# Two transformer layers with routed experts: results weighed by TensorE, rows of DRAM numbered by partition, gathers four ahead

## The chip, the core and the metric

The kernel runs on one core of one Trainium2 chip. The metric is the device time of one execution in microseconds (us). Before the change three runs took 934.81, 938.86 and 944.33 us, a median of 938.86. Engines are named as the profile names them: PE (TensorE), DVE (VectorE), ACT (ScalarE), POOL (GpSimd) and SP (SyncE, which only issues transfers here).

## The reference

The input X is 4 batches of 1024 tokens, 128 numbers each, in float32. Two layers follow one another, each an attention and then a mixture of experts, both added to X after a layer norm. Layer 0 has plain attention with rotary positions; layer 1 adds up three gated branches (compressed blocks, 64 chosen tokens, windows of 32). In the experts of each layer every token goes to the two of eight experts with the largest router values:

```
combine = zeros((T, E)).at[arange(T)[:, None], top_i].add(top_p)      # two weights a token
d = einsum('tei,eih->teh', silu(x @ Wg) * (x @ Wu), Wd)               # 352 hidden units in layer 0, 512 in layer 1
expert_out = einsum('te,teh->th', combine, d)                         # the weighted sum
```

Layer 0 adds a shared expert of 176 hidden units. In layer 1 the weights are softmax values over the experts that are close enough to the largest.

## The kernel before, in words

The 32 tiles of 128 tokens are two groups of 16 tiles (`GT`). A token of a group is row p of tile i. For each of the four pairs (layer, group) the routing computes, for both choices of each token, a place in a list sorted by expert, padded to 39 tiles (`EXPERT_TILES`) of 128 places. `tables` (L1621) turns this into two lists of indices: `token_at`, the row of `rows` in DRAM that a place takes, and `home_at`, the row of `home` in DRAM that its result goes to.

The expert loop handles tile after tile. POOL gathers 128 rows into one of four buffers `tile_x` (L640), PE transposes them (L784), multiplies by the expert's two weight matrices (L799; `weights_mem`, four buffers, loaded by SP in `tile_weights`), ACT applies the activation (L1214), DVE multiplies (L1455), PE multiplies by the third matrix (L791), ACT or DVE copies the result (L1203, L497), and POOL scatters it to `home` (L660). In a step s POOL first gathers tile s+3, then waits for the result of tile s-1 and scatters it.

When all tiles of a group have come home, SP's `results` (L534) loads them in four chunks c of four tiles, two choices k each: eight loads of 256 KB, in `normedT` for chunks 0 and 1, in `routed` for 2 and 3 (together `back`). `combine` adds weight times result to X. In three of the four cases DVE does three of four tiles by one fused operation each (L1786), and for the fourth ACT weighs (L1393) and POOL adds (L704). For layer 1's group 0 DVE does it all, beside the first expert tiles of group 1. Each `combined[c]` counts the chunk as added.

Every engine has its own program, written out as Python functions of the same names. What is executed beside what is fixed by `SECTIONS` and `STEPS`: while one group's attention and routing go on, the other group's expert steps are inserted at named places ("sum0", "routing11"), a number of steps at each, the same places on every engine. The order is: layer 0 attention of group 0 alone; layer 0 attention of group 1 beside the experts (0, 0); layer 1 attention of group 0 beside the experts (0, 1); layer 1 attention of group 1 beside the experts (1, 0); the experts (1, 1) alone (`experts_alone`), and the last results and stores. Layer 1's attention begins with the sum of the results ("start", "sum0" to "sum3"), then the layer norm: DVE's statistics (L1473), the variance step on POOL (`deviation`, L670 and L671), the normalised tiles (L1498), transposes (L856) and products (L864).

In the expert loop beside others PE's banks are 4 to 7, so banks 0 to 3 belong to the attention and the routing. `attention_mem` is carved up anew by each layer's attention; parts of it are free while the results are summed.

## Time and profile before

| | |
|---|---|
| runs | 934.81, 938.86, 944.33 us; median 938.86 |
| profiled execution | 941.67 us, span 939.6 us, mean granted clock 0.942 |
| PE products busy | 781.7 us, 83% of the span |
| DVE, ACT, POOL busy | 525.9, 339.7, 410.5 us |
| moved by DMA | 114.19 MB, 122 GB/s in the mean |

The span is what the profiler saw of one execution; the execution's own time is 2.07 us more. Busy shares are means over stages that differ: the stage of the last experts has PE busy nearly all the time, the seams between stages hardly. Shares of POOL leave out the time in which it issues a transfer only where the profile says so; here the indirect transfers (gathers and scatters) are listed as instructions of POOL with their durations.

### The profile page before, as it was taken

The numbers are of one execution on the slowest core, as the hardware profiler recorded it, in microseconds if no ns is written. First come the engines' busy times: TensorE is split into PE (matmuls) and PEld (weight loads), VectorE is DVE, ScalarE is ACT, GpSimd is POOL, SyncE is SP. The second block draws the span as 40 slices with busy tenths as digits, with TensorE's granted clock in tenths as the row PEclk, the third lists the DMA queues.
The fourth block names the chain that finished last, engine by engine and source line by source line (L and its number), as shares of the span: only waits on it lengthen the run. The fifth ranks groups of instructions, "written<-read, shape, count | busy, mean of one in ns | idle before, by whom it ended". The sixth has DMA issues, their size and how long they took to land.

```text
span 939.6 us, 17564 instructions
## 1 busy us (share of the span) xinstructions
PE 781.7 (83%) x5680; PEld 686.8 (73%) x5681; DVE 525.9 (56%) x1520; ACT 339.7 (36%) x757; POOL 410.5 (44%) x407
## 2 busy tenths in 40 slices
PE   4999977998998899689878775398898799799990
PEld 2676745885888798576778775378898788799990
DVE  4556667744654644266743648867456556644443
ACT  2324523452434333144454333235464342112221
POOL 2102120104426464376524662446247556466752
PEclk9999999999999999899899998599999999899995
DMA  8000012002325454741224455323246565787755
GB/s 296 1 1 1 1 45 61 8 24 64 94 77 152 144 158 117 244 140 52 85 63 120 122 140 150 91 60 118 83 131 201 159 207 183 243 257 233 238 158 140
DMA packets 89820, 114.19 MB, mean 122 GB/s; under 512 B 10896, under 2 KB 64016, under 8 KB 89360
## 3 DMA queue, kind: packets, MB, share of 16 engines
q1 hardware_dynamic: 79760, 92.75, 32.5%
q0 software_dynamic: 9984, 20.47, 7.9%
q8 instruction: 43, 0.70, 0.3%
q14 instruction: 33, 0.27, 0.1%
HBM read 96.66 MB, written 16.52 MB: 120 GB/s over the span
## 4 chain that ended last, share of the span: by engine, by line
PE 60%; DVE 17%; DMA 8%; ACT 5%; POOL 4%; issue 4%; SPq 1%; DVEq 0%; POOLq 0%; ACTq 0%
PE PS L799 18%; PE PS L791 8%; PE PS L917 5%; PE PS L893 5%; PE PS L906 3%; DMA tile_x<-rows,token_at 3%; PE PS L864 3%; PE PS L930 3%; PE PS L965 2%; DMA home<-tile_y,home_at 2%; DMA normedT<-home 2%; DVE stats L1473 2%; POOL rstd L671 2%; POOL home L660 2%; DVE X L1786 1%
## 5 line engine op out<-in xcount | busy, mean ns | idle before, releaser
L799 PE MATMUL PS<-tile_xT,weights_mem 128*128 128x128 f32 x2184 | 294.4, 281 | 26.2 <-DVE hidT L1455 10.5
L799 PEld LDWEIGHTS PS<-tile_xT,weights_mem 128*128 128x128 f32 x2184 | 275.2, 197 | 35.5 <-issue 14.6
L660 POOL DMA_INDIRECT home<-tile_y,home_at x156 | 158.1, 1013 | 236.8 <-ACT tile_y L1203 182.0
L640 POOL DMA_INDIRECT tile_x<-rows,token_at x156 | 158.2, 1014 | 120.9 <-DVE home_at L1632 55.1
L1455 DVE TENSOR_TENSOR hidT<-act_g,PS 128x512 f32<-128x512 f32 (+1 forms) x140 | 87.2, 623 | 122.8 <-PE PS L799 94.5
L791 PE MATMUL PS<-expert_mem,hidT 128*128 x1092 | 153.3, 281 | 2.5 <-ACT tile_y L1203 1.1
L791 PEld LDWEIGHTS PS<-expert_mem,hidT 128*128 128x128 f32 x1092 | 137.7, 196 | 6.2 <-issue 5.3
L1214 ACT ACTIVATE act_g<-PS 128x512 f32<-128x512 f32 (+1 forms) x140 | 76.8, 549 | 173.7 <-PE PS L799 173.1
L1203 ACT ACTIVATE tile_y<-PS 128x128 f32<-128x128 f32 x117 | 32.5, 278 | 120.3 <-PE PS L791 117.9
L1203 ACT ACTIVATE attention_mem<-PS 128x512 f32<-128x512 f32 (+4 forms) x62 | 38.0, 621 | 87.6 <-PE PS L906 48.5
L917 PEld LDWEIGHTS PS<-attention_mem 128*128 128x128 f32 x512 | 61.9, 196 | 7.3 <-issue 5.4
L917 PE MATMUL PS<-attention_mem 128*128 128x128 f32 x512 | 64.2, 280 | 2.6 <-issue 1.7
L893 PE MATMUL PS<-attention_mem 128*128 128x512 f32 x128 | 62.2, 612 | 4.8 <-ACT attention_mem L1203 4.8
L784 PE MATMUL PS<-con_sb,tile_x 128*128 128x128 f32 x156 | 44.4, 285 | 18.5 <-DMA tile_x<-rows,token_at 18.3
L1638 DVE TENSOR_REDUCE neg_max<-PS 128x1 f32<-128x1024 f32 x32 | 39.1, 1222 | 33.9 <-PE PS L893 33.8
L629 POOL TENSOR_TENSOR attention_mem<-attention_mem 128x512 f32<-128x512 f32 x16 | 20.2, 1266 | 67.3 <-DVE attention_mem L1648 67.3
L1252 ACT ACTIVATE attention_mem<-PS,neg_max 128x1024 f32<-128x1024 f32 x32 | 35.6, 1111 | 31.4 <-DVE neg_max L1638 31.2
L906 PEld LDWEIGHTS PS<-con_sb,attention_mem 128*128 128x128 f32 x256 | 29.6, 144 | 22.7 <-ACT attention_mem L1252 14.0
L486 DVE COPY tile_xT<-PS 128x128 f32<-128x128 f32 x39 | 11.3, 289 | 59.4 <-PE PS L784 59.4
L906 PE MATMUL PS<-con_sb,attention_mem 128*128 128x128 f32 x256 | 34.7, 280 | 10.1 <-ACT attention_mem L1252 7.6
L893 PEld LDWEIGHTS PS<-attention_mem 128*128 128x128 f32 x128 | 22.6, 196 | 22.4 <-issue 20.5
L784 PEld LDWEIGHTS PS<-con_sb,tile_x 128*128 128x128 f32 x156 | 22.8, 146 | 21.5 <-DMA tile_x<-rows,token_at 19.5
(245 smaller groups left out, 1085.9 us busy)
## 6 DMA issues: line engine op xcount, KB each, us to landing
weights_mem<-in_wg SPq DMA_DIRECT2D x78, 256.0 KB
weights_mem<-in_wu SPq DMA_DIRECT2D x78, 256.0 KB
weights_mem<-in_wg SPq DMA_DIRECT2D x78, 176.0 KB
weights_mem<-in_wu SPq DMA_DIRECT2D x78, 176.0 KB
rows<-routed SPq DMA_DIRECT2D x4, 1024.0 KB, 5.8
normedT<-home SPq DMA_DIRECT2D x16, 256.0 KB, 4.1
routed<-home SPq DMA_DIRECT2D x16, 256.0 KB, 5.1
tile_x<-rows,token_at POOLq DMA_INDIRECT x156
```

Source lines behind the costliest of these rows:

```text
L640: pool.indirect_dma_start(tile_x[:, t % X_BUFS, :], None, rows[l][g], bass.IndirectOffsetOnAxis(ap=token_at[:, n % 2, t:t + 1], axis=0)).t ...
L660: pool.indirect_dma_start(home[l][g], bass.IndirectOffsetOnAxis(ap=home_at[:, n % 2, t:t + 1], axis=0), tile_y[:, t % Y_BUFS, :], None).th ...
L784: nc.tensor.transpose(bank(tile_banks(alone, t % 2)[2], 0, P), tile_x[:, t % X_BUFS, 0:DIM], ident).then_inc(tileT_ready, 1)
L791: mm = nc.tensor.matmul(bank(tile_banks(alone, t % 2)[3], DIM, 2 * DIM), hidT[0:size, t % 2, j * P:(j + 1) * P], w_down[l][0:size, bass.ds ...
L799: mm = nc.tensor.matmul(bank(tile_banks(alone, c % 2)[m], j * P, (j + 1) * P), weights_mem[:, c % W_BUFS, m, j * P:(j + 1) * P], tile_xT[: ...
L893: mm = nc.tensor.matmul(bank(2 * (t % 2) * alone + hf), qT[:, t * P:(t + 1) * P], kT[:, hf * BANK:(hf + 1) * BANK], start=True, stop=True)
L906: mm = nc.tensor.transpose(bank((4 if alone else 2) + k // 4, (k % 4) * P, (k % 4 + 1) * P), probs[:, t % 2, k * P:(k + 1) * P], ident)
L917: mm = nc.tensor.matmul(bank(6 + t % 2 if alone else 2, 0, DIM), probsT[:, t % 2, k * P:(k + 1) * P], vo[:, k, :], start=(k == 0), stop=(k ...
L1203: return nc.scalar.activation(to, of, ACT.Copy)
L1214: done = nc.scalar.activation(act_g[:, c % 2, 0:ffn], of, ACT.Silu)
L1455: vec.tensor_tensor(h, g_sb, bank(up_bank, 0, ffn), ALU.mult).then_inc(hid_done, 1)
L1638: vec.tensor_reduce(neg_max[:, t % 2:t % 2 + 1], PS[:, s:s + 2, :].rearrange("p a n -> p (a n)"), X_AXIS, ALU.max, negate=True).then_inc(m ...
```

## The change

There are four parts. First, the weighted sums: ACT writes diagonal matrices of 128 by 128 with the weights of one tile and one choice (`diagonals`, a copy of the identity with a scale for each partition), 96 in all for three pairs; PE multiplies each by the tile of results and sums both choices in a bank (`weighed_results`, 8 products a chunk); DVE adds a chunk of 512 columns from the bank to X with one operation. The diagonals of (0, 0) are written during the routing of (0, 1), from its step 11 on, those of (0, 1) during the routing of (1, 0), steps 12 to 15, those of (1, 1) during the first expert tiles that run alone. Chunks use the banks 0, 1, 2, 2. For (1, 0) DVE still does all (`combine_alone`). ACT's weighing and POOL's additions are gone.

Second, a token's row in `rows` and `home` is 16p+i instead of 128i+p, so that a partition's 16 rows lie together: the store of 1 MB writes 8 KB runs and a load of results reads 2 KB runs, where all were 512 B. `tables` and the constant `padding` follow; `tables` has one operation more.

Third, POOL starts a group with four gathers instead of three, and in step s scatters tile s-1 first and gathers tile s+4 then.

Fourth, the loads of (1, 0)'s results are issued chunk by chunk, two loads ahead of each of the steps 1 to 4 of the experts (1, 1), instead of all eight ahead of step 1's weights.

```
-                sp.dma_start(rows[l][g].rearrange("(i p) d -> p i d", p=P), routed[:]).then_inc(rows_stored, 16)
+                sp.dma_start(rows[l][g].rearrange("(p i) d -> p i d", p=P), routed[:]).then_inc(rows_stored, 16)
...
-                        row = SLOTS + k * GTOK + c * HOME_TILES * P
-                        sp.dma_start(back[c][:, k], home[l][g][row:row + HOME_TILES * P, :].rearrange("(i p) d -> p i d", p=P)
-                                     ).then_inc(home_loaded[c], 16)
+                        row = SLOTS + k * GTOK
+                        choice = home[l][g][row:row + GTOK, :].rearrange("(p i) d -> p i d", p=P)
+                        sp.dma_start(back[c][:, k], choice[:, c * HOME_TILES:(c + 1) * HOME_TILES, :]).then_inc(home_loaded[c], 16)
...
-            results(1, 0)
             for s in range(-1, EXPERT_TILES):
+                if 1 <= s <= GT // HOME_TILES:
+                    results(1, 0, [s - 1])
                 step(1, 1, s)
...
-                for t in range(X_BUFS - 1):
+                for t in range(X_BUFS):
                     gather(l, g, t)
...
-                if s >= 0 and s + X_BUFS - 1 < EXPERT_TILES:
-                    gather(l, g, s + X_BUFS - 1)
                 if s >= 1:
                     t = s - 1
                     pool.wait_ge(down_done, before + t + 1)
                     pool.indirect_dma_start(home[l][g], bass.IndirectOffsetOnAxis(ap=home_at[:, n % 2, t:t + 1], axis=0),
                                             tile_y[:, t % Y_BUFS, :], None).then_inc(tile_sent[t % Y_BUFS], 16)
+                if s >= 0 and s + X_BUFS < EXPERT_TILES:
+                    gather(l, g, s + X_BUFS)
...
+            def weighed_results(l, g, of):
+
+                for c in of:
+                    n = sums_before(l, g) + c
+                    pe.wait_ge(home_loaded[c], 16 * 2 * (GROUPS * l + g + 1))
+                    pe.wait_ge(diagonals_made, 2 * HOME_TILES * (n + 1))
+                    if c == 3:
+                        pe.wait_ge(combined[2], 2 * (GROUPS * l + g + 1))
+                    for i in range(HOME_TILES):
+                        for k in range(2):
+                            mm = nc.tensor.matmul(bank(sum_bank(c), i * P, (i + 1) * P), diagonal[c][:, k, i, :], back[c][:, k, i, :],
+                                                  start=(k == 0), stop=(k == 1))
+                    mm.then_inc(weighed_sum, 1)
...
             def layer1_attention(g, tiles):
-                tiles("start", "sum0", "sum1", "sum2")
+                tiles("start")
+                pe.wait_ge(sh_added, GTOK // SH_TOKENS * GROUPS)
+                for c in range(GT // HOME_TILES):
+                    weighed_results(0, g, (c,))
+                    if c < 3:
+                        tiles(f"sum{c}")
...
+            def diagonals(l, g, of):
+
+                for c in of:
+                    act.wait_ge(weights_made, GROUPS * l + g + 1)
+                    for k in range(2):
+                        for i in range(HOME_TILES):
+                            t = c * HOME_TILES + i
+                            nc.scalar.activation(diagonal[c][:, k, i, :], ident, ACT.Copy, scale=weight[:, g, k, t:t + 1]).then_inc(diagonals_made, 1)
...
+                if (l, g) == (0, 1) and k >= 11:
+                    diagonals(0, 0, (k - 11,))
+                elif (l, g) == (1, 0) and 12 <= k < 16:
+                    diagonals(0, 1, (k - 12,))
...
+            experts_alone(act, step, 1, 1, tiles, lambda c: diagonals(1, 1, range(max(0, c - LOOP_FROM + chunks_of), c - LOOP_FROM + chunks_of + 1)))
...
+                    part = X[:, g * GT + c * HOME_TILES:g * GT + (c + 1) * HOME_TILES, :]
+                    dve.wait_ge(weighed_sum, sums_before(l, g) + c + 1)
+                    vec.tensor_tensor(part, bank(sum_bank(c)).rearrange("p (i d) -> p i d", d=DIM), part, ALU.add).then_inc(combined[c], 2)
```

## Rows read from the trace of the kernel before

**Rows 1.** Windows by stage: start:end and length in us, busy time, clock, DMA, GB/s

```profile
core 0: us, PE busy (x) PEld busy (x) DVE busy (x) ACT busy (x) POOL busy (x), PEclk, DMA share, GB/s
...
580.00:612.00 32.00, 10.17 (x69) 8.62 (x68) 27.86 (x123) 7.96 (x19) 12.72 (x18) 0.57 0.39 108
...
824.00:917.00 93.00, 91.61 (x807) 90.27 (x806) 38.31 (x98) 19.10 (x32) 60.72 (x64) 1.00 0.73 219
```

**Rows 2.** Waits of PE, 470:580 and 680:792: us in total, times, longest

```profile
PE PS L784 <- DMA tile_x<-rows,token_at: 7.6, 3, 2.7
...
PE PS L784 <- DMA tile_x<-rows,token_at: 6.6, 5, 2.8
```

**Rows 3.** Timeline of POOL: start us, us, operation, [idle before <- releaser]

```profile
519.73 0.98 POOL L660 DMA_INDIRECT home<-tile_y,home_at  x1 [2.46 <-ACT tile_y L1203]
522.64 0.24 POOL L670 TENSOR_SCALAR rstd<-mean_var 128x8 f32<-128x8 f32 x1 [1.94 <-DVE mean_var L1479]
...
524.84 1.11 POOL L640 DMA_INDIRECT tile_x<-rows,token_at  x1 [0.19 <-issue]
526.25 1.00 POOL L660 DMA_INDIRECT home<-tile_y,home_at  x1 [0.30 <-issue]
...
542.09 0.24 POOL L670 TENSOR_SCALAR rstd<-mean_var 128x8 f32<-128x8 f32 x1 [1.66 <-DVE mean_var L1479]
...
730.25 1.10 POOL L640 DMA_INDIRECT tile_x<-rows,token_at  x1 [0.20 <-issue]
```

**Rows 4.** Timeline at the seam into the experts (1, 1), several engines

```profile
800.51 2.10 SPq L547 DMA_DIRECT2D normedT<-home  x4
...
806.79 0.35 SPq L563 DMA_DIRECT2D weights_mem<-in_wg  x1
...
812.83 3.78 PE L799 MATMUL PS<-tile_xT,weights_mem 128*128 128x128 f32 x16 [5.94 <-DMA weights_mem<-in_wu]
...
818.02 2.31 DVE L1786 SCALAR_TENSOR_TENSOR X<-routed,weight,X 128x128 f32<-128x128 f32 x8
...
821.24 2.31 DVE L1786 SCALAR_TENSOR_TENSOR X<-routed,weight,X 128x128 f32<-128x128 f32 x8
```

**Rows 5.** Chain of waits, steady tiles of the last stage: start us, us, what

```profile
909.63 1.79 PE PS L799 x16
912.42 1.79 PE PS L799 x16
```

**Rows 6.** Timeline of the last results, several engines

```profile
919.36 2.03 SPq L547 DMA_DIRECT2D normedT<-home  x4
...
928.27 4.44 DVE L1786 SCALAR_TENSOR_TENSOR X<-routed,weight,X 128x128 f32<-128x128 f32 x12
...
929.64 0.69 ACT L1393 ACTIVATE routed<-routed,weight 128x128 f32<-128x128 f32 x2 [0.93 <-DMA routed<-home]
```

**Rows 7.** Timeline of ACT and DVE at the seam into layer 1, group 1

```profile
589.71 0.69 ACT L1393 ACTIVATE normedT<-normedT,weight 128x128 f32<-128x128 f32 x2 [8.97 <-DMA normedT<-home]
...
592.25 2.13 DVE L1786 SCALAR_TENSOR_TENSOR X<-normedT,weight,X 128x128 f32<-128x128 f32 x6 [0.42 <-DMA normedT<-home]
...
601.53 1.78 DVE L1786 SCALAR_TENSOR_TENSOR X<-routed,weight,X 128x128 f32<-128x128 f32 x6
...
605.85 0.20 DVE L1626 SCALAR_TENSOR_TENSOR number_at<-PS,number_at 128x39 f32<-128x39 f32 x1
```

**Rows 8.** Timeline of SP and PE at the seam into layer 1, group 0

```profile
378.88 0.42 SPq L592 DMA_DIRECT2D expert_mem<-in_wd  x1
...
395.72 1.62 PE L799 MATMUL PS<-tile_xT,weights_mem 128*128 128x128 f32 x6 [3.45 <-ACT tile_xT L1203]
```

**Rows 9.** Timeline: a DVE operation on 512 columns of a bank, four scaled ACT copies

```profile
385.35 0.69 DVE L1689 TENSOR_TENSOR attention_mem<-attention_mem,PS 128x512 f32<-128x512 f32 x1 [1.93 <-ACT attention_mem L1299]
...
402.64 1.27 ACT L1393 ACTIVATE routed<-routed,weight 128x128 f32<-128x128 f32 x4
```

**Rows 10.** Windows of 2 us in which loads ran: 512 B results, then weights

```profile
921.00:923.00 2.00, 0.00 (x0) 0.00 (x0) 0.00 (x0) 0.00 (x0) 0.00 (x0) 0.50 1.05 305
810.00:812.00 2.00, 0.00 (x0) 0.00 (x0) 0.15 (x1) 0.00 (x0) 0.73 (x1) 0.50 1.05 377
```

**Rows 11.** The page's DMA queues: packets, MB, share of sixteen engines' span

```profile
q0 software_dynamic: 9984, 20.47, 7.9%
```

107 lines of the change are left out of this document (45 added, 62 removed).

## The prediction

> **What bounds the kernel now.** I read the windows by stage first. From 824 to 917 us, when the last group's expert tiles run alone, the matrix engine (PE) is busy 91.6 of 93.0 us; from 580 to 612 us only 10.2 of 32, at a granted clock of 0.57 [rows 1]. So the expert tiles are PE's own work, and time is lost at the seams, where results come home from DRAM. Next, PE's waits by releaser: between 470 and 580 us PE stood 7.6 us for gathered tiles in three places, between 680 and 792 us 6.6 us in five [rows 2]. POOL's timeline says why: a variance step (two short operations) stands in its queue ahead of the gather, as the one from 522.64 us stands ahead of the gather at 524.84 us [rows 3]. Then the seam into the last group: eight result loads go out from 800.51 us, the next tile's weights only at 806.79 us, and PE waits 5.94 us for them and runs the first tile at half clock, 3.78 us for sixteen products [rows 4] against 1.79 later [rows 5]. Last the end of the kernel [rows 6] and the two seams into layer 1 [rows 7, 8].
>
> **The change, part by part.** The sum is made against the profiled execution, 941.67 us (span 939.6 and 2.07 around it); the median of the three runs, 938.86, is 2.8 lower.
>
> *Gathers.* In POOL's order the gather of tile t follows the scatter of tile t-5, before and after. Nothing changes in a steady run of tiles; a gather comes earlier only where POOL has something else between two steps. All of the 14.2 us [rows 2] is the upper bound. The lower one is 0, since POOL is nearly full there: a scatter or gather takes 0.98 to 1.1 and 0.30 between them [rows 3], 1.28 a piece, two a tile. What is gained is one piece moved into POOL's idle time. Before 522.64 us POOL idled 1.94, which holds a piece: 1.3 gained. The variance step at 542.09 has an idle 1.66 before it [rows 3] too, and the stall behind it is freed for some 1.7: 3.0 in the first stretch. In the second, the gather at 730.25 us [rows 3] moves ahead of its variance step by about 2.3; with a little idle time elsewhere I take 2.5. Queued behind the moved gather is now that variance step, up to 1.28 later; the vector engine (DVE) waits for it, but mostly after a tile's product that it must do anyway. Gain 5.5.
>
> *The seam at 800 us.* Two loads now precede each tile's weights instead of eight. Four took 2.10 us [rows 4], so the weights that went out at 806.79 go out some 4 us earlier, after taking off 1.28 for the fourth first gather, which POOL issues ahead of the old group's last scatters. Lost now: 5.94 waiting, and 2.0 by half clock (3.78 less 1.79; the levels are 1.2 and 2.4 GHz), 7.9; that is the upper bound. What is late next is DVE: with a chunk's eight additions (2.31) its step is 3.22, from 818.02 to 821.24 us [rows 4], against 2.79 a tile (909.63 to 912.42) [rows 5]. Four such steps cost 1.7; two of them pay 0.8 of that today. The fourth gather costs 0.4 of its 1.28, as tile 4 isn't due at once. ACT's eight diagonal copies, 2.55 by four in 1.27 [rows 9], leave 0.67 of a step for the tile's one activation; without DVE's longer step as cover they would cost a few tenths each. DMA, last: 4.2 MB of results and weights and 0.5 MB of tiles take 15.4 us at 305 GB/s and 12.5 at 377 [rows 10]; at the slower rate the fourth tile's weights are 2.3 late, and I charge half, 1.1. 7.9 - 0.9 - 0.4 - 1.1 makes 5.5 (lower bound 3).
>
> *Result loads.* Runs of 512 B become runs of 2 KB. The 512-byte results moved at 305 GB/s (921 to 923 us), the weights, 2 KB runs, at 377 [rows 10]: 2 MB take 5.6 us instead of 6.9. "DMA: Bandwidth & Descriptors" of the Trainium skill, "Why small descriptors are slow (HBM only)", has a fixed overhead of about three cycles a packet, by which an estimate for the two sizes gives a factor of 1.13 and not the rows' 1.24; the tail would then gain 0.5 us less.
>
> *Tail.* Loads go out from 919.36, the last chunk lands at 929.64, and DVE, 4.44 for the last two chunks from 928.27, ends at 932.7 [rows 6]. After: the last chunk lands near 927, but PE must multiply, 8 products in 1.9 at half clock (half of 3.78 [rows 4]) or 0.9 at full [rows 5]; DVE adds 512 columns in 0.69 [rows 9]; and chunk 3 waits for chunk 2's addition, as they share a bank. From chunk 2's landing at 926: 1.9 + 0.7 + 1.9 + 0.7 and 0.3 between give 931.5, gain 1.2; at full clock 929.5, gain 3.2. I take 2.0.
>
> *Seam at 585 us.* Chunk 1's additions began at 592.25 and took 2.13 [rows 7]; it lands some 1.5 earlier, then come 1.9 of products, 0.7 of addition and a wait: 0.6 lost, 0.9 gained. In the second half chunk 3's additions, 1.78 [rows 7], become 0.69: 1.1 more. ACT's 10 us of diagonals lie in its idle 8.97 before 589.71 [rows 7] and the loads' time. One more table operation on DVE, 0.20 as its neighbour [rows 7], goes off. Gain 1.8, bounds 0.5 to 3.
>
> *Seam at 386 us.* Here PE has tiles to do, and now waits for the results itself, with the second group's tiles queued behind. It waited 3.45 there before, for a copy behind ACT's weighing [rows 8]. PE gets 1.9 and three times 0.9 more, 4.6; DVE gets back twice 1.1, the loads 0.8. Eight diagonal copies ahead of group 0's last tile hold back its scatter by about 2, uncovered; the 2 MB weight load issued at 378.88 [rows 8], behind which the results land anyway, hides most. Cost 1.0, bounds from 4.5 lost to 1.5 gained. The other tables: 0.3 lost in all. Row numbers of partition and tile swapped in stores and POOL's additions gone I cost at nothing: no wait ended on them.
>
> Sum: 5.5 + 5.5 + 2.0 + 1.8 - 1.0 - 0.3 = 13.5; 941.67 becomes 928.2, and a median like the one shown 925.4, say 926.
>
> **Rivals.** *POOL stays full.* The gathers, whose order against the scatters is unchanged, come no earlier where it counts, four ahead in name only (here the change would not do what it says), and the seam at 386 us costs its 4.5. That leaves 5.5 + 2.0 + 1.8 - 4.5 - 0.3 = 4.5, 934 by the median. For it: the unbroken 0.30 gaps between POOL's pieces; against it: the idle 1.94 and 1.66 [rows 3]. Chance 0.27.
>
> *All stalls go*: gathers 14.2, the 800 us seam 7.9, the tail 3.2, the others as before: 25.8 of gain, 913. POOL's fullness and DVE's longer steps speak against it. Chance 0.10.
>
> *Slower: scattered rows.* A token's row is now 16p+i instead of 128i+p, so neighbours in a gather or scatter lie 8 KB apart, where they lay 512 B or a few times that. If such rows collide in DRAM, each transfer of POOL's queue takes longer. That queue took 7.9% of sixteen engines' span [rows 11] for 312 transfers: 0.24 us each, 0.48 a tile. In the lone stage DMA was busy 0.73 of the time [rows 1], 2.04 of each 2.79; it becomes the bound once these transfers take 2.6 times as long. At four times a tile takes 3.46, 0.67 more over 33 tiles: 22 lost, 8.5 more than the sum gains, 947 by the median. Against it: layer 1's weight rows lie 16 KB apart, and moved at 377 GB/s [rows 10]. The page named above, "Latency and other measured facts", reports half the rate at large power-of-two row pitches and infers such collisions; its pitches start at 512 KiB, and no row here has one. Chance 0.06.
>
> **How the numbers follow.** The forecast has 0.57: 926, with 919 to 932 from its bounds. The range over all cases, 914 to 936, leaves out the slower rival and the far ends. About 1% (9.4 us) is what a measurement of this kernel can tell from no change; its runs spread from 934.8 to 944.3. The forecast is under 929.5 in four fifths of its cases, 0.46; with the second rival and a few of the first's, faster has 0.59, same 0.33, slower 0.08.
>
> **What would show it.** Gathers: PE's waits for tile_x near 528, 547 and 734 us gone and a shorter one near 533; if they remain with POOL gapless, the first rival. The seam at 800: no tile at half clock, weights issued between result loads, steps of 3.2 while DVE sums. Tail: DVE's last addition some 11.3 us after the first load's issue instead of 13.3. Seam at 386: PE waiting for chunk 0. Scattered rows: POOL's queue well above 7.9%. I am wrong if the waits at the seams end on ACT's copies or on PE's clock, which I gave a few tenths.

## The result, and the profile after

The kernel after took 937.81 us, the median of 20 runs (929.76 to 942.92), beside 945.34 for the kernel before in 20 runs (934.81 to 948.79). The ratio is 0.9926, with a 95% interval of 0.9903 to 0.9948: 7.0 us of gain, 0.74%, where 13.5 were forecast. The 937.8 lies 1.8 us above the range of 914 to 936. Of the 11.8 us between forecast and result about half is the baseline: the three runs shown had a median 6.5 us below that of the 20. The rest is the gain, half as large as the sum said.

The profiled execution took 935.84 us, its span is 934.0. From its page, the span, the busy times and POOL's queue:

```profile
span 934.0 us, 17953 instructions
...
PE 807.5 (86%) x5872; PEld 710.1 (76%) x5873; DVE 512.3 (55%) x1464; ACT 359.3 (38%) x829; POOL 395.6 (42%) x383
...
q0 software_dynamic: 9984, 20.47, 8.0%
```

The work moved as the change says: PE has 26 us more than before, DVE 14 and POOL 15 less, ACT 20 more. POOL's queue stands at 8.0%, against 7.9% [rows 11], so in that queue the rows that are now scattered in DRAM cost nothing that can be seen. For the loads of results this is different, as `no_rows` shows below.

Where the 5.6 us between the two spans lie is read from POOL's timelines: with the starts of its gathers and scatters as marks, both kernels fall into the same stretches (times in us, worked out from those starts; a seam runs from a scatter of the old group's last tiles to one of the new group's first). Each column is one execution, and with unchanged code such a stretch can differ by several us from profile to profile (last section), so a row counts for as much as the experiments bear out.

| stretch | before | after | change | forecast |
|---|---|---|---|---|
| start to the first gather (unchanged code) | 184.08 | 185.66 | +1.6 | 0 |
| layer 0, group 1's attention and routing | 188.26 | 189.02 | +0.8 | 0 |
| seam at 386 | 53.94 | 53.45 | -0.5 | +1.0 |
| layer norm of layer 1, group 0, variance step | 11.33 | 14.83 | +3.5 | 0 |
| rest of that attention: gathers, first stretch | 38.86 | 35.50 | -3.4 | -3.0 |
| seam at 585 | 50.16 | 49.40 | -0.8 | -1.8 |
| layer 1, group 1: gathers, second stretch | 95.66 | 92.96 | -2.7 | -2.5 |
| seam at 800 | 44.32 | 39.73 | -4.6 | -5.5 |
| tail | 22.62 | 21.42 | -1.2 | -2.0 |
| all that is left | | | +1.7 | +0.3 |

The two gather stretches and the seam at 800 came out near their size. One large row, 3.5 us lost at a variance step, has no term in the sum at all, and at the other three seams the reasons are others than those given, as the experiments show.

At the two places where PE waited for gathered tiles [rows 2] the waits after are (PE's waits, 470 to 580, then 680 to 792: total, times, longest):

```profile
PE PS L777 <- DMA tile_x<-rows,token_at: 4.0, 5, 2.2
...
PE PS L777 <- DMA tile_x<-rows,token_at: 3.5, 2, 3.0
```

They fell from 7.6 to 4.0 and from 6.6 to 3.5. Of the waits that the forecast named, those near 528, 547 and 734 us are gone or under 1 us, and the one near 533 is left with 2.25 of its 2.39; a wait of 3.00 at 719.08 stands about where there were two, of 1.51 and 1.34. The windows that answer to [rows 1] at the seams at 585 and 800:

```profile
580.00:612.00 32.00, 19.30 (x143) 17.73 (x141) 20.91 (x95) 13.96 (x44) 7.74 (x8) 0.79 0.40 123
...
786.00:824.00 38.00, 34.01 (x288) 32.38 (x287) 23.05 (x76) 17.82 (x50) 21.82 (x23) 1.00 0.79 250
```

At 585 PE is busy nearly twice as long as in [rows 1] and the clock is 0.79 instead of 0.57, yet the seam gave 0.8 us: the added products are PE's own work on the path. At 800 the clock stays at full. In the timeline of that seam, several engines:

```profile
800.32 0.81 SPq L561 DMA_DIRECT2D normedT<-home  x2
...
801.88 0.34 SPq L576 DMA_DIRECT2D weights_mem<-in_wg  x1
...
807.39 2.02 PE L792 MATMUL PS<-tile_xT,weights_mem 128*128 128x128 f32 x16
808.47 2.31 DVE L1808 SCALAR_TENSOR_TENSOR X<-normedT,weight,X 128x128 f32<-128x128 f32 x8 [0.38 <-DMA normedT<-home]
...
815.81 2.05 PE L792 MATMUL PS<-tile_xT,weights_mem 128*128 128x128 f32 x16 [0.88 <-DVE tile_xT L498]
```

The weights go out 1.56 us after the first results instead of 6.28 [rows 4], the tile that ran at half clock in 3.78 takes 2.02. Late next are DVE, as forecast, for which PE waits 0.88, and the gathered tiles: in the window from 786 to 824 PE waits 1.5 us for them in two places, where the forecast had charged 0.4.

### The profile page after: what moved, and what is told of

Read it like the earlier page. It is cut to its first block, busy times and chain, and to the rows that moved or that the text cites. A ratio compares the mean times of both kernels' runs of the same rounds, so it can differ in the third digit from the quotient of the medians.

```text
span 934.0 us, 17953 instructions
## 1 busy us (share of the span) xinstructions
PE 807.5 (86%) x5872; PEld 710.1 (76%) x5873; DVE 512.3 (55%) x1464; ACT 359.3 (38%) x829; POOL 395.6 (42%) x383
## 4 chain that ended last, share of the span: by engine, by line
PE 62%; DVE 17%; POOL 5%; DMA 5%; ACT 5%; issue 5%; SPq 1%; DVEq 0%; POOLq 0%; ACTq 0%
PE PS L792 17%; PE PS L784 8%; PE PS L900 6%; PE PS L924 5%; PE PS L913 3%; PE PS L937 3%; DMA tile_x<-rows,token_at 3%; PE PS L871 3%; PE PS L972 3%; PE PS L864 3%; POOL home L672 2%; POOL rstd L685 2%; PE PS L981 2%; DVE hidT L1468 1%; PE PS L777 1%
## 5 line engine op out<-in xcount | busy, mean ns | idle before, releaser
L792 PE MATMUL PS<-tile_xT,weights_mem 128*128 128x128 f32 x2184 | 290.5, 279 | 17.0 <-DVE hidT L1468 8.2
L792 PEld LDWEIGHTS PS<-tile_xT,weights_mem 128*128 128x128 f32 x2184 | 271.6, 195 | 26.3 <-issue 13.9
L654 POOL DMA_INDIRECT tile_x<-rows,token_at x156 | 154.4, 990 | 129.5 <-DVE home_at L1647 57.4
L784 PEld LDWEIGHTS PS<-expert_mem,hidT 128*128 128x128 f32 x1092 | 135.8, 194 | 8.6 <-issue 7.2
L900 PE MATMUL PS<-attention_mem 128*128 128x512 f32 x128 | 65.0, 636 | 4.8 <-ACT attention_mem L1216 4.8
L498 DVE COPY tile_xT<-PS 128x128 f32<-128x128 f32 x39 | 11.3, 289 | 53.2 <-PE PS L777 51.6
L1216 ACT ACTIVATE tile_xT<-PS 128x128 f32<-128x128 f32 x117 | 31.9, 272 | 7.7 <-PE PS L777 7.5
```

The lines of the kernel that those rows point to most:

```text
L654: pool.indirect_dma_start(tile_x[:, t % X_BUFS, :], None, rows[l][g], bass.IndirectOffsetOnAxis(ap=token_at[:, n % 2, t:t + 1], axis=0)).t ...
L784: mm = nc.tensor.matmul(bank(tile_banks(alone, t % 2)[3], DIM, 2 * DIM), hidT[0:size, t % 2, j * P:(j + 1) * P], w_down[l][0:size, bass.ds ...
L792: mm = nc.tensor.matmul(bank(tile_banks(alone, c % 2)[m], j * P, (j + 1) * P), weights_mem[:, c % W_BUFS, m, j * P:(j + 1) * P], tile_xT[: ...
L900: mm = nc.tensor.matmul(bank(2 * (t % 2) * alone + hf), qT[:, t * P:(t + 1) * P], kT[:, hf * BANK:(hf + 1) * BANK], start=True, stop=True)
L1216: return nc.scalar.activation(to, of, ACT.Copy)
```

## The experiments

Each ratio is against runs of the kernel before made beside it on the same chip, with its 95% interval. A difference of under 0.004 between two kernels is within what these intervals allow. Unless the text says otherwise, a kernel is the one after with the edit shown.

### The parts undone, one by one and together

`no_gathers`:

```
-                for t in range(X_BUFS): gather(l, g, t)
+                for t in range(X_BUFS - 1): gather(l, g, t)
...
+                gather(l, g, s + X_BUFS - 1)        # ahead of step s's scatter
-                gather(l, g, s + X_BUFS)            # behind it
```

> The changed kernel with POOL's order as it was before the change: the gather of tile s+3 ahead of the scatter of tile s-1, three gathers ahead of a group. Theory A (the gathers gained what was forecast, and took part of it back elsewhere): the waits for tile_x between 470 and 580 us and between 680 and 792 us return, 3.4 and 2.5 us by the drift between the two traces, while the variance step at 423 us comes 1.28 us earlier again and the transposes behind it run at full clock (2.6 us); in sum 2 to 4.6 us slower than the changed kernel, that is 3 to 5.5 us under the kernel before. Rival B (POOL stays full, the gathers gain nothing): within 1 us of the changed kernel, 7.5 us under the kernel before, with the waits for tile_x unchanged.

`no_chunks`:

```
+            results(1, 0)
             for s in range(-1, EXPERT_TILES):
-                if 1 <= s <= GT // HOME_TILES:
-                    results(1, 0, [s - 1])
```

> The changed kernel with all eight result loads of group (1,0) issued ahead of the next weights, as before the change. Theory A: the stall on weights and the tile at half clock at the seam near 800 us return, and the seam costs what the drift between the traces shows as saved there, 4.6 us: some 3 us under the kernel before. By the forecast it would be 5.5 us. Rival B: most of that saving came from the larger runs of the loads (2 KB), which stay: then under 2 us slower than the changed kernel.

`no_rows`, with the tables and `padding` of before:

```
-  rows[l][g].rearrange("(p i) d -> p i d", p=P)
+  rows[l][g].rearrange("(i p) d -> p i d", p=P)
...
-  choice[:, c * HOME_TILES:(c + 1) * HOME_TILES, :]           # runs of 2 KB
+  home[l][g][row:row + HOME_TILES * P, :].rearrange("(i p) d -> p i d", p=P)   # 512 B
```

> The changed kernel with rows numbered by tile again, results loaded in runs of 512 B, and the tables' arithmetic of before. Theory A: each of the seams near 390 and 590 us and the tail gets its results 0.5 to 1.3 us later, 2 to 3.5 us slower in sum, 4 to 5.5 us under the kernel before. Rival B (scattered rows collide: the new numbering slows the POOL queue's transfers): the share of that queue falls below 7.9% and the kernel is faster than the changed one.

`sums_only` has all three edits, so of the change only PE's sums are left.

> The kernel before with the sums on the matrix engine and their diagonals alone; gathers, row numbers and the loads of group (1,0) as before. Theory A (a chunk is 16 matrix records, 1.95 us at full and 3.75 us at half clock, twice the price used in the forecast, and the first chunk's diagonals hold back the last tile of group (0,0)): 3 to 5 us slower than the kernel before, lost between 370 and 430 us; nothing gained at 590 us and in the tail, where the products take as long as the additions saved. By the forecast's prices (1.9 and 0.9 us a chunk): within 1 us of the kernel before. Rival B (the losses in the changed kernel's trace are dips of the clock that have nothing to do with the sums): 2 us faster.

Measured: `no_gathers` 0.9975 (0.9951 to 0.9998), `no_chunks` 0.9978 (0.9947 to 1.0010), `no_rows` 0.9927 (0.9897 to 0.9957), `sums_only` 1.0000 (0.9973 to 1.0026). Against the 0.9926 of the whole change the gathers are worth 4.6 us, the chunked loads 4.9, the rows 0 within 3.5, and the sums on PE, alone, nothing. (4.6 and 4.9 are more than the whole 7.0, by no more than the intervals leave open.) The stretches say it again where it belongs: the seam at 800 is 45.24 in `no_chunks`, and the first gather stretch 38.76 in `no_gathers`. The second gather stretch says less: six kernels of this document that keep the four gathers (`no_rows`, `tail_dve`, `tail_dve_kept`, `var_first`, `parts_spread`, `pool_in_tail`) took 95.6 to 96.4 us there, as long as before, at a granted clock of 0.95 where the kernel after had 0.98. PE's waits for the tiles are as short in them, 3.2 to 4.2 us in that stretch, so it is the waits that show the gathers' gain there and not the 2.7. Without the gathers PE's waits there are back (470 to 580, then 680 to 792):

```profile
PE PS L777 <- DMA tile_x<-rows,token_at: 7.5, 3, 2.6
...
PE PS L777 <- DMA tile_x<-rows,token_at: 5.1, 3, 2.7
```

Why the rows gave nothing is seen where the last results are loaded. From 1.64 to 3.64 us after the first load's issue, the place of the first line of [rows 10], the kernel after and then `no_rows` moved:

```profile
916.57:918.57 2.00, 0.00 (x0) 0.00 (x0) 0.00 (x0) 0.00 (x0) 0.00 (x0) 0.50 0.91 228
914.54:916.54 2.00, 0.00 (x0) 0.00 (x0) 0.00 (x0) 0.00 (x0) 0.00 (x0) 0.50 1.05 311
```

The runs of 2 KB went at 228 GB/s and not at the 377 of the forecast, slower than those of 512 B. It is so in every kernel of this document: 226 to 256 GB/s at that place in the fourteen with 2 KB runs, 282 to 321 in the six with 512 B. Only 4 us later are the longer runs ahead, 387 against 298. Why they start slowly is open.

### The seam at 386: what holds it?

In the kernel after, PE's timeline from here into the layer norm:

```profile
380.88 0.93 PE L784 MATMUL PS<-expert_mem,hidT 128*128 x6 [2.16 <-DVE hidT L1468]
...
382.86 3.25 PE L972 MATMUL PS<-xT,shared_mem 128*128 128x256 f32 x8
...
394.24 2.02 PE L864 MATMUL PS<-normedT,attention_mem 128*128 128x128 f32 x16 [1.16 <-DVE X L1709]
...
400.12 1.95 PE L864 MATMUL PS<-normedT,attention_mem 128*128 128x128 f32 x16
...
426.68 1.97 PE L849 MATMUL PS<-con_sb,normed 128*128 128x128 f32 x8 [2.04 <-DVE normed L1511]
...
429.33 3.78 PE L871 MATMUL PS<-par_sb,normedT 128*128 128x128 f32 x16 [0.69 <-ACT normedT L1216]
```

PE waits 2.16 us for a product that hangs on ACT's activation, and ACT writes chunk 0's diagonals from 377.25 to 379.68 first. `diag_later` moves them past group 0's last tile:

```
-                if (l, g) == (0, 1) and k >= 11:
-                    diagonals(0, 0, (k - 11,))
+                if (l, g) == (0, 1) and k >= 12:
+                    diagonals(0, 0, (k - 12,) if k < 14 else (2, 3))
```

> The changed kernel with the first chunk's eight diagonal copies moved behind the next shared-expert activation, out of the way of the last tile of group (0,0). Theory A (these copies hold back that tile's activation, PE then waits 2.16 us for it, and may fall to half clock for the next products): from the scatter of tile 36 to that of tile 38 it takes 6.0 us again instead of 7.7, in every run; with the clock spared up to 3.4 us, so 1.5 to 3.4 us faster than the changed kernel, 9 to 11 us under the kernel before. Rival B (the results come only behind the 2 MB weight load, which hides it): the 1.7 us return at once as a wait for the results and the time stays that of the changed kernel, 7 us under the kernel before.

Measured 0.9968 (0.9938 to 0.9998): no gain, and the seam takes 55.12 us instead of 53.45, though the last tile's two steps fell from 7.72 to 6.01 us, the 6.02 of before. SP and PE show why:

```profile
383.33 0.42 SPq L605 DMA_DIRECT2D expert_mem<-in_wd  x1
...
390.35 1.76 SPq L561 DMA_DIRECT2D normedT<-home  x4
...
396.12 3.75 PE L864 MATMUL PS<-normedT,attention_mem 128*128 128x128 f32 x16 [3.99 <-DMA normedT<-home]
```

PE waits 3.99 us for the first results, until 12.8 us after the issue of `wd1`, the 2 MB load ahead of them, which by the trace's list of transfers takes 9.7 us to land, until 393.0. In the kernel after it went out at 381.22 and landed 10.7 later, and the sum began 13.0 after its issue, the last 1.16 of PE's wait being for DVE. So what ACT saves PE waits for again, now for the load. `wd1_later` issues the results first:

```
-                if g == 0: sp.wait_ge(tables_ready, 2 * GROUPS); load wd1
                 results(0, g)
+                if g == 0: sp.wait_ge(tables_ready, 2 * GROUPS); load wd1
```

(with `diag_later`'s edit).

> The changed kernel with the first chunk's diagonals moved behind the shared expert's activation, as in the run before, and the 2 MB load of the second layer's down weights issued behind the result loads of group (0,0) instead of ahead of them. Theory A (the results land 12.7 to 13.8 us after that weight load's issue whatever else is done, so whatever the diagonals delay is hidden by it): the first products start within 1.5 us of the shared expert's last addition instead of 4 us after it, and from the scatter of tile 36 to that of tile 7 of the next group it takes some 50 us where the run with the diagonals moved alone took 55.1 and the changed kernel 53.4; 2 to 4 us faster than the changed kernel. Rival B (the results wait for the last scatter, not for the load): it stays at 53 to 55 us, no gain.

Measured 0.9944 (0.9914 to 0.9974). PE's sum now starts at 389.58 and doesn't wait for a load. What the load had held up is above all the last scatter: `results` waits until group 0's tiles have landed in `home`, and SP stood for that (from 374 to 400 us: total, times, longest; `diag_later`, then `wd1_later`):

```profile
SPq L550 <- DMA home<-tile_y,home_at: 6.4, 1, 6.4
```

```profile
SPq L550 <- DMA home<-tile_y,home_at: 3.7, 1, 3.7
```

From the last scatter's start to the first result load's issue it is 7.5 us in the one and 4.4 in the other (8.5 in the kernel before, 8.1 after); the first four result loads then need much the same to land, 4.7 and 4.2 in the median. But the seam takes 53.57 us, so the gain doesn't come through. PE and ACT there:

```profile
389.58 2.05 PE L864 MATMUL PS<-normedT,attention_mem 128*128 128x128 f32 x16 [0.41 <-DVE X L1709]
...
387.03 7.10 ACT L1294 ACTIVATE attention_mem<-con_sb,weight 128x128 f32<-128x128 f32 x24
394.04 0.25 ACT L1216 ACTIVATE tile_xT<-PS 128x128 f32<-128x128 f32 x1
...
394.44 1.25 PE L792 MATMUL PS<-tile_xT,weights_mem 128*128 128x128 f32 x6 [2.80 <-ACT tile_xT L1216]
```

The 24 diagonals that I had moved stand ahead of the next tile's copy on ACT for 7.10 us. `diag_spread` keeps the loads so and spreads the diagonals among the tiles:

```
+                if (l, g) == (0, 1) and k in (12, 13):
+                    diagonals(0, 0, (k - 12,))
...
-                tiles("start", "sum0", "sum1", "sum2")
+                tiles("start"); diagonals(0, 0, (2,)); tiles("sum0"); diagonals(0, 0, (3,)); tiles("sum1", "sum2")
```

> The changed kernel with the second layer's weight load behind the result loads of group (0,0), and the diagonals of that group spread: the first two chunks behind two activations of the shared expert, the third behind the copy that starts the next group's first tile, the fourth behind its first two tiles. Theory A (with the load out of the way, ACT's 24 diagonals in a row held the copy of the first tile for 2.8 us and PE fell to half clock): PE waits under 0.5 us for that copy, and from the scatter of tile 36 to that of tile 7 of the next group it takes 50 to 51 us instead of 53.6; 3 to 4 us faster than the changed kernel, ratio 0.988 to 0.990. Rival B: another wait takes its place, 53 us again and ratio 0.993.

```profile
389.56 2.05 PE L864 MATMUL PS<-normedT,attention_mem 128*128 128x128 f32 x16 [0.41 <-DVE X L1715]
391.45 0.83 PE L792 MATMUL PS<-tile_xT,weights_mem 128*128 128x128 f32 x6
```

In PE's timeline the tile follows at once. Measured 0.9910 (0.9877 to 0.9942), and the seam takes 49.30 us instead of 53.45. The 4.2 us are a reading of this stretch, which `parts_spread` below repeats with 49.34; between the two ratios, 0.9910 and 0.9926, the difference is within the intervals. Three holders stood one behind the other, the 2 MB load, the diagonals' place and the tile, and removing one or two of them was worth nothing. In the profile 3.2 us of these 4.2 are lost again after 650 us (below, on the clock).

### The variance step behind the gather

`var_first` lets POOL hold back its gathers where the layer norm's second variance step is due:

```
-                tiles("sum2", "sum3", "ln0")
-                deviation(0, GT // 2, GT, LN_EPS)
+                tiles("sum2", "sum3")
+                tiles("ln0")                            # its gathers are held back
+                deviation(0, GT // 2, GT, LN_EPS)       # and issued here
```

> The changed kernel, but at the second half's variance step of the sum near 420 us POOL does that step first and the two gathers of that place after it. Theory A (the gather moved ahead of the variance step delays it by 1.28 us or two, and the transposes behind it run at half clock): from the scatter of tile 7 to that of tile 8 of group (0,1) it takes 11.3 to 11.8 us again instead of 14.8; 1.3 to 3.4 us faster than the changed kernel. Rival B (the step waits for the statistics and not for POOL; the longer stretch is a dip of the clock): no change beyond 1 us, 14.8 or 12.3 us there.

Measured 0.9903 (0.9869 to 0.9937). The stretch is 11.58 us, the 11.33 of before; in the kernel after it is 14.83. PE in `var_first`, at the lines of 426.68 and 429.33 above:

```profile
427.11 1.09 PE L856 MATMUL PS<-con_sb,normed 128*128 128x128 f32 x8 [1.10 <-DVE normed L1518]
...
428.94 2.05 PE L878 MATMUL PS<-par_sb,normedT 128*128 128x128 f32 x16 [0.74 <-ACT normedT L1223]
```

In the kernel after a gather from 422.22 to 423.18 stands ahead of the variance step. PE's wait is 0.94 longer for it, and the transposes and products behind it run at half clock, 1.97 and 3.78 instead of 1.09 and 2.05: the clock makes 2.6 us of the loss, the delay 0.9. Only the delay comes with the gather each time: in `no_rows`, `tail_dve`, `wd1_later`, `diag_spread` and `act_in_tail` the same gather stands there, PE waits 1.5 to 2.1 us, the products behind run at full clock, and the stretch is 12.3 us; in `diag_later`, `no_chunks`, `no_sums` and `pool_in_tail` it is 14.8 to 14.9 again. The two ratios, 0.9903 and 0.9926, are 2.2 us apart, which is within the intervals. This profile's span, 939.6, doesn't show the gain: it lost 3.3 us at the seam at 585, 2.7 in the second gather stretch, and 4.2 where a stall common to both ended at the other level of the clock (PE, first after, then `var_first`):

```profile
656.87 1.16 PE L792 MATMUL PS<-tile_xT,weights_mem 128*128 128x128 f32 x8 [3.23 <-DVE hidT L1468]
657.87 1.06 PE L784 MATMUL PS<-expert_mem,hidT 128*128 x8
```

```profile
657.94 2.07 PE L799 MATMUL PS<-tile_xT,weights_mem 128*128 128x128 f32 x8 [3.24 <-DVE hidT L1475]
659.81 1.91 PE L791 MATMUL PS<-expert_mem,hidT 128*128 x8
```

The stretch from the first scatter of (1, 0) to its eleventh is 62.39 us in the one and 66.58 in the other, with waits of 3.23 and 3.24 in it. It was 62.0 to 62.4 in fourteen profiles, 63.8 in `tail_dve_kept` and over 65 in `no_gathers`, `var_first`, `diag_spread`, `parts` and `parts_spread`. What decides it is open.

### The tail: who made it shorter?

The kernel after, several engines, and SP's wait ahead of its last instructions in before and in after (total, times, longest):

```profile
914.93 1.76 SPq L561 DMA_DIRECT2D normedT<-home  x4
...
919.19 6.55 PE L864 MATMUL PS<-normedT,attention_mem 128*128 128x128 f32 x32 [7.27 <-DMA normedT<-home]
...
925.58 1.95 PE L864 MATMUL PS<-routed,attention_mem 128*128 128x128 f32 x16
...
928.48 2.02 PE L864 MATMUL PS<-routed,attention_mem 128*128 128x128 f32 x16 [0.94 <-DVE X L1798]
...
930.61 0.69 DVE L1798 TENSOR_TENSOR X<-PS,X 128x512 f32<-128x512 f32 x1 [2.28 <-PE PS L864]
```

```profile
SPq L243 <- PEq L243: 4.4, 1, 4.4
```

```profile
SPq L242 <- PEq L242: 0.2, 1, 0.2
```

DVE's last addition ends 16.4 us after the first load's issue, against 13.3 before [rows 6]: the sums are 3 us later. Yet the tail is 1.2 us shorter, since a wait of 4.4 at the program's end is gone. To part the two, `tail_dve` takes PE out of the last sums, `tail_dve_kept` also gives PE idle products behind each chunk, and `before_tail_dve` takes ACT's weighing and POOL's additions out of the last sums of the kernel before:

```
-            weighed_results(1, 1, range(GT // HOME_TILES))                    # tail_dve: PE
-            combine(1, 1, range(GT // HOME_TILES))                            # DVE
+            for c in range(GT // HOME_TILES): combine_alone(1, 1, c)
...
+            for c in range(GT // HOME_TILES): pe.wait_ge(combined[c], 2 * 2 * GROUPS); 4 idle products   # tail_dve_kept
```

```
-            combine([(1, 1, c) for c in range(GT // HOME_TILES)])             # before_tail_dve: POOL
-            weigh(1, 1, range(GT // HOME_TILES))                              # ACT
-            combine(1, 1, range(GT // HOME_TILES))                            # DVE
+            combine(1, 1, range(GT // HOME_TILES), by_pool=0)
```

> The changed kernel with the last group's sum done by DVE alone, 32 weighted additions, and no matrix products in the tail; the diagonals are still made. DVE needs 2.31 us a chunk, so its last addition ends some 9.3 us after the first chunk lands, where PE and DVE now need 12.1: 2.8 us earlier. Theory A (the kernel before lost 4.4 us at its very end because SP waited for PE's queue, which had had no work since 916 us; with products in the tail that wait is 0.2): the 4.4 us return and the kernel is 1 to 2 us slower than the changed one. Rival B (that wait belongs to POOL's additions or to the slower stores of the kernel before): the wait stays at 0.2 and the kernel is 2.8 us faster.

> As the run with the last sum by DVE alone, and PE does four idle products (their result is not used) behind each chunk's addition. Theory A: the wait for PE's queue at the end is 0.2 us, and the kernel is 2.8 us faster than the changed kernel, some 4 us faster than with DVE alone. Rival B: the idle products change nothing against the run with DVE alone.

> The kernel before with the last group's sum done by DVE alone: no weighing on ACT and no additions on POOL in the tail. DVE's last addition then ends about where it did, 13.4 us after the first load's issue. Theory A (the 4.4 us that SP waits at the very end of the kernel before come from POOL's additions in the tail, not from PE's idleness): that wait falls to 0.2 and the kernel is some 4 us faster than the kernel before. Rival B (it belongs to the kernel before as such): the wait stays and the time is the same within 1 us.

Measured 0.9894 (0.9851 to 0.9938), 0.9921 (0.9888 to 0.9953) and 0.9959 (0.9930 to 0.9988). In `before_tail_dve` the wait is 0.2 and 3.9 us are gained, with DVE doing more; in `tail_dve` it is 0.2 too with PE idle, and in `tail_dve_kept` with PE at work. So neither PE's activity nor DVE's makes that wait; POOL's additions or ACT's weighing do. Two kernels put back one of the two each, on top of `tail_dve`, as four operations whose results are not used:

```
+            pool.wait_ge(home_loaded[3], 16 * 2 * 2 * GROUPS)                 # pool_in_tail
+            for i in range(HOME_TILES): nc.gpsimd.tensor_tensor(tile_x[:, i, :], back[3][:, 0, i, :], back[3][:, 1, i, :], ALU.add)
```

```
+            act.wait_ge(home_loaded[3], 16 * 2 * 2 * GROUPS)                  # act_in_tail
+            for i in range(HOME_TILES): nc.scalar.activation(tile_x[:, i, :], back[3][:, 0, i, :], ACT.Copy)
```

> The run with the last sum by DVE alone, and POOL adds the last chunk's two results of four tiles into a buffer that nobody reads, beside DVE. The four additions end before DVE's last one. Theory A (arithmetic on POOL close to the end is what SP waits for there): SP's last wait is 4 to 5 us again instead of 0.2, the stretch from the last scatter to the end takes 23 to 24 us instead of 19.3. Rival B (ACT's weighing brought it): 0.2 and 19.3 us.

> The run with the last sum by DVE alone, and ACT copies the last chunk's first results of four tiles into a buffer that nobody reads. Theory A (POOL): SP's last wait stays at 0.2 us, 19.3 us from the last scatter to the end. Rival B (ACT): 4 to 5 us, 23 to 24 us.

Measured 0.9948 (0.9904 to 0.9992) and 0.9913 (0.9871 to 0.9954). SP's last wait is 3.3 us with POOL's additions and 0.2 with ACT's copies, and the tails take 22.77 and 18.79 us. Timeline of `pool_in_tail`, DVE and POOL, and then DVE in `tail_dve`:

```profile
925.17 5.20 DVE L1810 SCALAR_TENSOR_TENSOR X<-routed,weight,X 128x128 f32<-128x128 f32 x16
925.81 1.93 POOL L758 TENSOR_TENSOR tile_x<-routed 128x128 f32<-128x128 f32 x4 [11.42 <-DMA routed<-home]
```

```profile
919.64 4.53 DVE L1807 SCALAR_TENSOR_TENSOR X<-routed,weight,X 128x128 f32<-128x128 f32 x16
```

POOL ends at 927.74 and the program at 936.2, 8.5 us later; in the kernel before its last addition ended at 931.12 and the program at 939.6, again 8.5. DVE's sixteen operations beside POOL's four took 5.20 instead of 4.53 (4.53 in `act_in_tail` as well, beside ACT's copies). "GPSIMD Engine Reference" of the Trainium skill, "8. Key points", has POOL share its memory interfaces with DVE and contend with DVE's instructions of two memory inputs, and these rows agree.

### Several mended at once, and the same without PE's sums

`parts` joins `diag_later`, `wd1_later` and `var_first`, and leaves PE only the tail's last chunk; `parts_warm` adds idle products ahead of the two table products near 585 us, to hold the clock into the sums:

```
+            for c in range(3): combine_alone(1, 1, c)                         # parts: DVE
+            combine(1, 1, (3,))
...
+                if (l, g) == (1, 0): 14 idle products                         # parts_warm, twice
```

> As the run with the five edits, without the idle products near 585 us. If full clock there is worth what the rows show, it is 1 to 2.5 us slower than that run, with the first two chunks' products there at 6 us again; if not, the two are the same.

> The changed kernel with five edits: the first chunk's diagonals and the second layer's weight load moved as above; POOL's variance step ahead of the held gathers near 420 us; in the tail DVE sums three chunks and PE the fourth; and 28 idle products on PE while it waits for the tables near 585 us, so that the products of the first two chunks there run at full clock (3.7 us for two instead of 6.2). Expected 3 us from the seam near 390, 1.3 to 3 from the variance step, 2 to 3 from the tail, 1 to 2.5 from the idle products: 7 to 10 us faster than the changed kernel, ratio 0.982 to 0.985 to the kernel before. Rival (the clock dips move elsewhere, and a seam that is shortened only meets the next wait): 3 us, ratio 0.989.

Measured 0.9910 (0.9881 to 0.9940) and 0.9916 (0.9886 to 0.9947), far from the 0.982 to 0.985 expected of `parts_warm`; in their profiles the seam at 585 took 52.4 and 53.0 us instead of 49.4. The idle products did give the full clock, but only to one chunk (PE in `parts_warm`):

```profile
589.70 2.02 PE L871 MATMUL PS<-normedT,attention_mem 128*128 128x128 f32 x16 [0.24 <-issue]
...
594.82 3.68 PE L871 MATMUL PS<-normedT,attention_mem 128*128 128x128 f32 x16 [3.10 <-DMA normedT<-home]
```

The next one waits 3.10 us for its load and runs at half clock. `no_sums` starts from the kernel before and takes over the gathers and the chunked loads, with the tail by DVE alone; `no_sums_var` adds `var_first`'s edit. `parts_spread` is the kernel after with `diag_spread`, `var_first` and the tail by DVE alone, without the diagonals of (1, 1):

```
+                for t in range(X_BUFS): gather(l, g, t)                       # no_sums, in the kernel before
+                gather(l, g, s + X_BUFS)                                      # behind the scatter
+                if 1 <= s <= GT // HOME_TILES: results(1, 0, [s - 1])
+            combine(1, 1, range(GT // HOME_TILES), by_pool=0)
```

> The kernel before with two parts of the change, the gathers four ahead and the result loads of group (1,0) by chunks, and the last group's sum by DVE alone; no diagonals and no sums on PE anywhere, row numbers as before. Theory A (the sums on PE cost at the seams near 390 and 590 us about what they save, and the tail's gain is POOL's absence): the parts add up, 4.6 + 4.9 + 3.9, some 13 us under the kernel before, ratio 0.984 to 0.988, 4 to 7 us faster than the changed kernel. Rival B (the sums are needed: POOL's additions at the seams meet the gathers four ahead): no faster than the changed kernel, ratio 0.992.

> As the run without sums on PE, and POOL's variance step ahead of the held gathers near 420 us. Theory A (a gather ahead of the variance step costs 0.7 us at full clock and up to 3.3 with the dip that its wait can bring): 0.7 to 3 us faster than without, the stretch from the scatter of tile 7 to that of tile 8 at 11.3 to 11.9 us. Rival B (no such delay without the sums): the same time.

> The run with the diagonals spread, with POOL's variance step ahead of the held gathers, and the last group's sum by DVE alone with no diagonals for it. By the rows 3 + 1 to 3 + 1.5 us under the changed kernel: ratio 0.984 to 0.987. If the run without any sums on PE is as fast, the sums on PE are worth nothing even with their waits removed.

Measured 0.9865 (0.9834 to 0.9896), 0.9862 (0.9831 to 0.9892) and 0.9823 (0.9792 to 0.9854). Without any sum on PE the change gains 5.8 us more than as it was made, 3.4 of it in the tail by the stretches (17.97 against 21.42). `var_first`'s edit, added to that, changes nothing that the ratios show. `parts_spread` is the fastest, 925.29 us against 943.02 for the kernel before beside it, with its seam at 386 at 49.34; its lead over `no_sums_var`, 0.4%, is within the intervals, so even with their waits removed the sums on PE are not shown to be worth anything.

## Why the prediction was wrong

Three steps failed: the price of a chunk's products was half of what it is, the result loads were given a rate that they didn't have, and the variance step behind a gather was put at nothing. Of the 13.5 us, 11.0 were for the gathers and the seam at 800, which by undoing them are worth 4.6 and 4.9. The other terms, 2.0 + 1.8 - 1.0 - 0.3 = 2.5, came to nothing: the sums alone measured 1.0000 and the rows 0.

**The price of a chunk's products** was halved. "8 products in 1.9 at half clock [...] or 0.9 at full" took the row's sixteen for sixteen products. They are records: a chunk's eight products of 4-byte numbers leave sixteen records, 1.95 us at full clock and some 3.7 at half. This step fails in three terms. At 386 us the four chunks take 7.9 instead of 4.6; at 585 two chunks take 6.23; in the tail the first two take 6.55.

**The tail**, 2.0 forecast and 1.2 measured (in six other kernels with this tail it was 20.1 to 22.5 us long, so 0.1 to 2.5), is near by luck, as two errors offset each other. "DVE's last addition some 11.3 us after the first load's issue" was 16.4: the products at twice the price, and chunk 3 a further 0.94 behind the addition that empties the bank it shares. Against it stand 4.2 us between that addition and the program's end that the sum held constant, and that hung on POOL's additions, which I "cost at nothing: no wait ended on them". One did, SP's 4.4.

**The variance step** was seen and waved off: "up to 1.28 later; DVE waits for it, but mostly after a tile's product that it must do anyway". At 423 us PE waited for it, 0.94 more, and in this profile the half clock behind that wait cost 2.6 on top, as it did in some of the other kernels with this gather and not in others. I had warned only of clock at the seams, where whole results are awaited.

**The gathers**: 5.5 forecast, 4.6 by undoing them, 3.4 and 2.7 by stretch against 3.0 and 2.5, where only the first is steady from kernel to kernel. The mechanism held: the waits named are gone or short, POOL's idle time takes in a piece where a variance step stands, and the rival of a full POOL falls. Not in the sum are 2.3 us they gave at 386 (55.76 in `no_gathers`, 53.45 after) and the loss at 423, where the same order of POOL's queue works against PE.

**The seam at 800**: 5.5 forecast, 4.6 in the stretch, 4.9 undone. Weights between the result loads and no tile at half clock came as forecast. Of the charges, DVE's came near (0.9 net, PE waited 0.88); the gathers' did not (0.4, PE waited 1.5), and for the late weights, charged 1.1, PE has no wait there: the near total is partly offsetting errors.

**The seam at 585**: 1.8 forecast, 0.8 measured. The first half's statistics begin 15.8 us after the last scatter of (0, 1) instead of 13.5, as the products take longer than the additions did, and the second half gains nothing, since chunk 3's products wait 2.51 us for DVE, which does the statistics first (PE and DVE after):

```profile
592.17 6.23 PE L864 MATMUL PS<-normedT,attention_mem 128*128 128x128 f32 x32
...
599.65 1.64 DVE L1486 BATCH_NORM_STATS2 stats<-X 128x6 f32<-128x128 f32 x8
601.89 0.66 DVE L1798 TENSOR_TENSOR X<-PS,X 128x512 f32<-128x512 f32 x1
602.69 2.51 PE L864 MATMUL PS<-routed,attention_mem 128*128 128x128 f32 x16 [2.51 <-DVE X L1798]
...
606.37 1.64 DVE L1486 BATCH_NORM_STATS2 stats<-X 128x6 f32<-128x128 f32 x8
...
612.28 1.07 PE L849 MATMUL PS<-con_sb,normed 128*128 128x128 f32 x8 [2.10 <-issue]
```

The wait on the shared bank was named for the tail and forgotten here. What is gained is the clock: these transposes took 1.94 before and 1.07 after.

**The seam at 386**: -1.0 forecast; the sums alone cost 2.1 there (56.04 against 53.94) and the gathers paid that back. That the 2 MB load "hides most" of the diagonals was right, and `diag_later` shows it. "DMA: Bandwidth & Descriptors" of the Trainium skill, "Queues, rings and completion order", has a ring's descriptors consumed in order, by which results issued behind that load would land late. The rows bear this out in small part at most: once issued, the first results needed 4.7 us to land in `diag_later`, behind the load, and 4.2 in `wd1_later`, ahead of it. The 7.0 us between the two issues in `diag_later` are mostly SP's wait for the last scatter, which the load holds up in another queue. What I did not ask is whether that load had to go first: with the order turned and the diagonals spread the seam gives 4.2 us.

**Result loads of 2 KB**: this step fails too. A factor of 1.24 in rate was read off rows of weights, and the loads' worth was put into the tail and the seams. The same loads moved at 228 GB/s in 2 KB runs and at 305 before, where 377 was forecast; undone, they are worth 0 within 3.5 us.

**The chances**: faster by over 1% had 0.59; it fell into "within 1%", 0.33. The first rival's total, 934 on the shown median, was nearest, but its reason was wrong.

## What to carry to other kernels

Before pricing a product by a row, divide the row's count by the products that the code issues: a count of records is not a count of products. When a step is moved ahead in a queue, price what now stands behind it by the wait and by the clock after the wait, at each place where it stands, not in the mean. A rate read off one kind of transfer is not yet that of another with the same run length. And where a stall has a holder, look for the next one: here the load, the diagonals and the copy had to be moved together before the seam gave 4 us.

## What was not expected of the hardware

Additions on POOL near the end delay the program's end to 8.5 us after the last of them, in two kernels alike; ACT's copies in the same place do not, and the mechanism is open. Result loads in runs of 2 KB, 8 KB apart in DRAM, moved 226 to 256 GB/s in their first 2 us at full flow, where runs of 512 B moved 282 to 321. The first 184 us, whose code is the same in all, took 181.7 to 187.0 us, and one stall of 3.2 us was followed by the full clock in some profiles and half in others, worth 4.2 us; the second gather stretch, the variance step and the seam at 585 vary too, by 2.5 to 6 us: a gain of 3 us in one stretch of a profile can be hidden, or made, by that alone.
